# Eight clears of a spare buffer on GpSimd, once a pair, between the gathers of the last graph layer

**Profile.** One profiled execution on the slowest core, in us unless ns is written; L12 is line 12 of the kernel. 1 busy time (PEld: TensorE's weight loads), 2 busy tenths in 40 slices (PEclk: granted clock), 3 DMA queues, 4 the chain that ended last, 5 costly groups with the idle time before them and its releaser, 6 DMA issues.

```text
span 664.3 us, 6782 instructions
## 1 busy us (share of the span) xinstructions
PE 452.2 (68%) x2017; PEld 278.5 (42%) x2017; DVE 484.5 (73%) x1483; ACT 290.0 (44%) x335; POOL 338.3 (51%) x492
## 2 busy tenths in 40 slices
PE   4112199999999999999995389763365256339332
PEld 4112176444445565554454266642243144224211
DVE  2555726989893867993166675899988979897687
ACT  2665566456962542899523031122323222233223
POOL 6233230665562232652000755777777777777770
PEclk9555589999998999999999658866875676575665
DMA  8999985999993122599202131222222222221220
GB/s 321 399 427 425 425 311 200 368 410 410 398 317 95 67 89 74 221 396 426 94 16 68 49 100 53 53 51 59 59 52 59 59 54 59 59 59 52 64 60 16
DMA packets 29966, 115.83 MB, mean 174 GB/s; under 512 B 8492, under 2 KB 16902, under 8 KB 21158
## 3 DMA queue, kind: packets, MB, share of 16 engines
q1 hardware_dynamic: 19970, 76.84, 29.7%
q0 software_dynamic: 9952, 38.49, 18.6%
HBM read 111.15 MB, written 4.16 MB: 174 GB/s over the span
## 4 chain that ended last, share of the span: by engine, by line
PE 38%; POOL 25%; DMA 15%; issue 9%; DVE 9%; ACT 3%; SPq 1%; DVEq 0%; POOLq 0%
PE ps L123 36%; POOL G L969 19%; DMA ring<-in_adjT_dram 11%; POOL Go L969 5%; DMA rows<-in_adj_dram 2%; DVE agg L1995 1%; DVE G L1992 1%; ACT binT L1059 1%; PE ps L1351 1%; DVE G L1980 1%; PE ps L1360 1%; DVE I L1628 1%; DMA G<-near2f,WIX 1%; DVE st L1895 1%; ACT G L1212 0%
## 5 line engine op out<-in xcount | busy, mean ns | idle before, releaser
L969 POOL DMA_INDIRECT G<-near,IX x147 | 141.9, 965 | 44.8 <-issue 44.5
L123 PE MATMUL ps<-ring,hwu 128*128 128x512 f32 (+3 forms) x264 | 108.5, 562 | 0.0
L123 PE MATMUL ps<-ring,xT_s 128*128 128x512 f32 (+1 forms) x264 | 106.0, 545 | 0.0
L1628 DVE FIND_INDEX8 I<-V,rows 128x8 uint32<-128x452 f32 (+1 forms) x132 | 81.5, 621 | 0.0
L1638 DVE MAX8 V<-rows 128x8 f32<-128x452 f32 (+1 forms) x132 | 79.4, 614 | 0.8
L123 PE MATMUL ps<-E,M 128*128 128x273 f32 (+2 forms) x192 | 67.8, 525 | 17.3 <-DVE IO L1871 11.1
L123 PE MATMUL ps<-ident,agg 128*128 128x128 f32 (+1 forms) x44 | 13.9, 409 | 94.3 <-DVE agg L1995 93.3
L123 PEld LDWEIGHTS ps<-ring,hwu 128*128 128x128 f32 (+1 forms) x264 | 48.8, 194 | 59.1 <-issue 58.8
L1059 ACT ACTIVATE binT<-ring 128x2708 bf16<-128x2708 f32 (+2 forms) x22 | 52.7, 2407 | 32.2 <-DMA ring<-in_adjT_dram 32.2
L1074 ACT ACTIVATE binT<-ring 128x2708 bf16<-128x2708 f32 (+1 forms) x22 | 54.0, 2455 | 25.0 <-PE ps L123 23.4
L123 PEld LDWEIGHTS ps<-E,M 128*128 128x128 f32 x192 | 47.5, 272 | 36.2 <-issue 25.3
(11 more groups left out here) (267 smaller groups left out, 817.3 us busy)
## 6 DMA issues: line engine op xcount, KB each, us to landing
ring<-in_adjT_dram SPq DMA_DIRECT2D x46, 1354.0 KB, 19.2
rows<-in_adj_dram POOLq DMA_DIRECT2D x17, 1354.0 KB, 9.9
rows<-in_adj_dram SPq DMA_DIRECT2D x4, 1354.0 KB, 26.2
G<-near,IX POOLq DMA_INDIRECT x147, 2.6
xT_s<-in_xT_dram SPq DMA_DIRECT2D x1, 1354.0 KB, 6.2
out_dram<-yo SPq DMA_DIRECT2D x21, 64.0 KB
near2f<-hwu SPq DMA_DIRECT2D x5, 256.0 KB
near<-pd SPq DMA_DIRECT2D x4, 256.0 KB
```

Source lines behind the costliest of these rows:

```text
L123: return pe.matmul(dst, lhsT, rhs, start=start, stop=stop, skip_group_check=True)
L969: pool.indirect_dma_start(out=dst, out_offset=None, in_=table, in_offset=bass.IndirectOffsetOnAxis(ap=index, axis=0)).then_inc(signal, 16)
L1628: return dve.max_index(I64[0:rn(n), n % 2, 8 * s:8 * s + 8], V64[0:rn(n), n % 2, 8 * s:8 * s + 8], segment(n, s))
```

**Timings so far.**

| what | value |
|---|---|
| time, median of 3 runs | 665.62 us (665.48 to 666.82) |
| the profiled execution's own time | 666.06 us |
| its span in the trace | 664.3 us |
| VectorE busy | 484.5 us (73%) |
| TensorE busy | 452.2 us (68%) |
| GpSimd busy | 338.3 us (51%) |
| ScalarE busy | 290.0 us (44%) |
| chain that ended last | PE 38%, POOL 25%, DMA 15%, issue 9%, DVE 9% |
| in that chain: GpSimd's gathers into `G` and `Go` | 19% and 5% |

**Task.**

```python
s = node_feats @ msg_w[:, :D].T
d = node_feats @ msg_w[:, D:].T
messages = gelu(s[:, None, :] + d[None, :, :] + msg_b)
aggregated = einsum('ijd,ij->id', messages, adj)
combined = concatenate([node_feats, aggregated], axis=-1)
new_feats = combined @ upd_w.T + upd_b
h = gelu(new_feats) + node_feats
h = (h - mu(h)) / sqrt(var(h) + eps) * ln_w + ln_b
# and then, around every layer:
x = layernorm(x + h)
```

**Change tried.** Ahead of the seven gathers of each pair's first block (n even, so 11 times), after the wait for `v_agg`, GpSimd clears one half of a new buffer `spare` (two halves of 128 x 128 f32) eight times, the halves in turn. Each clear raises `o_look` by one and, from the third on, waits until the clear two before it is done. Nothing reads `spare`.

```diff
+REST = 8
...
+        spare = sb("spare", [P, 2, P])
...
             pool.wait_ge(s_n3, 16 * len(GROUPS2))
+            pauses = itertools.count()
+
+            def pause():
+
+                for _ in range(REST):
+                    k = next(pauses)
+                    if k >= 2:
+                        pool.wait_ge(o_look, 9 * NB + k - 1)
+                    pool.memset(spare[:, k % 2, :], 0.0).then_inc(o_look, 1)
+
             def gather_listed(g):
...
                     if n < LEAD3:
                         pool.wait_ge(c_d, len(GROUPS2))
                     else:
                         pool.wait_ge(v_agg, n - LEAD3 + 1)
+                    if n % 2 == 0:
+                        pause()
                     for k in range(TOP):
                         gather(G3[0:rn(n), n % QUEUE3, k, :], near3[:, :], IX[0:rn(n), n, k:k + 1], s_g[n % QUEUE3])
```

More of the change, by code:

```diff
@@ L1 @@
+import itertools
 from contextlib import ExitStack
```

**Effect.** Run time went up by 2.4%.

| | before | after |
|---|---|---|
| time, median | 666.47 us (10 runs, 662.04 to 667.55) | 682.10 us (10 runs, 676.64 to 686.69) |
| ratio after / before | | 1.0242, 95% interval 1.0208 to 1.0277 |
| profiled execution: time, span | 666.06, 664.3 us | 682.25, 680.5 us |
| GpSimd busy | 338.3 us | 354.2 us |
| VectorE busy | 484.5 us | 486.8 us |

The kernel became 15.6 us slower by the medians, 2.4%. Line 969 of before is line 972 of after, 1969 is 1984, 1980 is 1995, 1877 is 1892, 1925 is 1940.

What follows compares the result with a forecast made beforehand. The prediction took GpSimd's stream of gathers in the last layer to bound the kernel's end. It summed 665.6 us before, plus 13.2 for the clears, less 0.5 for slack, to 678.3 us, range 674.5 to 684.0.

Steps and rivals of the forecast that it cites:

- the stream is the bound, with under 1 us of slack: Last layer: GpSimd issues gathers back to back, held up by no engine; at most a microsecond to spare at the end.
- 38.4 us of issue time: GpSimd's idle time from 440 us on that is the 0.30 us of issue between two gathers.
- The 0.5 us taken off for slack: End of the last layer: up to 1 us of spare time ahead of the last list, entered as 0.5 us off.
- The price of eight clears: Each pair in GpSimd's stream: 8 x 0.14 = 1.1 us plus a 0.06 us tail, about 1.2 us.
- the term of 13.2 us: Last layer's gather stream: eight clears at about 1.2 us a pair, over 11 pairs, added to the kernel's time.
- The rival that would have kept the time at 665.6 us: The queue behind GpSimd sets the 1.24 us a gather, so clears run meanwhile; within 0.2% had chance 0.03.
- the first clears hiding in the 0.30 us of issue (675 us): Each set's first clears fit the issue time between gathers, leaving 0.9 us a pair; no separate chance given.
- every clear waiting out its own end (690 us): In each set every clear takes 0.28 us, making 2.2 us a pair; no separate chance given.

**Why the prediction was right, and which term it mis-sized.**

**The main cause.** GpSimd issues the last layer's 191 gathers back to back, the other engines finish 17 to 18 us behind the start of the last one, and the 88 clears were put into this stream, in 11 sets of eight. In the trace they take 17.0 us of it and lengthen it from 242.9 to 257.1 us, start of the first to start of the last gather. With the buffer kept and no clears the kernel took 666.2 us (ratio 0.9994); with all 88 clears moved into a 61 us wait of GpSimd earlier in the kernel, 667.1 us (1.0010); with 16 clears a pair instead of 8, 696.9 us (1.0435). The cost belongs to the clears and to their place in the stream, and it grows about in proportion to their number.

**That the stream is the bound, with under 1 us of slack: right.** It was read from GpSimd waiting for no other engine, from a wait of 0.24 us of VectorE for the last block, and from at most a microsecond ahead of the last list. The prediction counted 38.4 us of issue time and left out 11.0 us of the same kind ahead of the list gathers; the reading is the same with them. Before the change the chain that ended last left GpSimd's stream at 601 us and ran through VectorE's work on the last blocks, so near the end the two engines were all but level; that the stream bound it there too rests on the 0.24 us and on what came out. After the change GpSimd waited for nobody, VectorE's waits for block gathers rose from 13.0 to 25.2 us, and the chain stays in the stream to its last gather at 663.1 us. The 0.5 us taken off for slack is there: the last list gather's start was 4.1 us ahead of the operation that takes the list up before and 3.5 us after, and from that start to the end of the span it was 17.9 and 17.4 us.

**The price of eight clears: the mis-sized term.** It was right where VectorE leaves them alone and too small for six sets of eleven. Eight were put at 1.2 us, from clears 0.14 us apart at the kernel's start. A set alone takes 1.24 us, less 0.13 us that the next gather's issue time gives back, so 1.1 us. But five of the eleven sets took 1.87 us and one 1.45 us. That is the missed step: the rows at the start stand beside a few short clears of VectorE, which left GpSimd's at 0.20 us, and what VectorE does at the new place was not looked at. At the sets of 1.87 us VectorE's four tensor_scalar operations into the table `A`, 1.37 us together, had begun some 0.2 us before the clears, and at the set of 1.45 us 0.95 us before them. Where the clears began first, they took 1.24 or 1.25 us and those operations 1.73 to 2.25 instead of 1.37 us. The same clears ahead of the second block, where these operations mostly do not fall, took 1.24 or 1.25 us in ten sets of eleven, in both runs of it. So the term of 13.2 us was 17.0 us of clears less 1.5 us of issue time, 15.5 us; 1.3 us of it came back because fewer gathers took over 1.00 us (23 instead of 31; all gathers 186.0 to 184.7 us), which was not foreseen either. The stream grew by 14.2 us. That it came so near the 13.2 us is partly luck: the clears cost 3.8 us more than forecast, and 2.8 us came back in two places that the sum did not have.

**The sum.** Forecast 678.3 us in a range of 674.5 to 684.0, measured 682.1 us. Of the distance, about 1 us is that of the stream (14.2 against 13.2 us) and 0.9 us the kernel before, whose median over ten runs was 666.5 and not 665.6 us. The rest, about 2 us, lies ahead of the last layer, which the sum left unchanged: in the profiled execution the layer began 2.5 us later than before. In another profiled execution of the changed kernel it began at 403.2 us and not at 406.0, the stream was 257.6 us, and the span was 678.2 us. With the buffer kept and no clears it began at 402.6 us, which speaks against the buffer as the cause. The delay arose over 100 us ahead of the first clear: GpSimd's search for neighbours ended at 303.7 us before and at 306.2 us after, and the first clear began at 410.7 us. So no clear had run by then. Over all traces the last layer began at 402.6 to 403.8 us in the three kernels without clears in it and at 403.2 to 407.1 us in the five traces with them. That may be the spread of the earlier layers; why it is larger in most programs with the clears stays open.

**The rival that would have kept the time at 665.6 us** was that the queue behind GpSimd sets the pace of a gather, so that clears run while it works off its backlog. It is out: 8 more clears a pair lengthened the clears by 13.2 us and the stream by 13.9 us. Of the two misses in size that the prediction named, the first clears hiding in the 0.30 us of issue (675 us) happened to less than half: 0.13 us a set came back. The other, every clear waiting out its own end (690 us), did not come about: a set alone of 1.24 us is a clear every 0.15 us, not every 0.28.

**What is not settled.** Moved ahead of the second block, the clears were 3.2 and 4.2 us shorter in the traces, but the kernel took 678.1 us (ratio 1.0187) once and 679.7 us (1.0172) the second time, against 682.1 (1.0242) and 679.7 (1.0204) at the original place. The intervals overlap, so no gain is shown. In the second comparison the gathers together were 2.4 us longer at the new place, nearly all of it in single gathers of over 1.00 us, 27 instead of 21. The longest, 1.30 to 1.34 us instead of 0.94, are those that began 0.17 to 0.20 us behind VectorE's add into `msgo`, the list's messages: five against one. Whether VectorE causes them was not tried.

**What to carry to other kernels.**

Ask of an engine that looks half idle (GpSimd was 51% busy here) whether its one stream ends the kernel. Here it waited for no other engine and the others had under a microsecond to spare at the end, so clears of 0.15 us each cost the kernel about their full time, and the same clears in one of its long waits cost nothing that the runs could tell from zero. Take the price of an operation from rows at the place where it will stand, or look up what the neighbouring engine does there: GpSimd's clears cost half as much again beside VectorE's tensor_scalar operations.

**What the runs showed of the hardware that was not expected.**

- GpSimd, once started, kept its pace through a whole row of short instructions and not only through one. With 88 clears of GpSimd in one row, a VectorE copy of 128x22 f32 that began 0.15 us behind the first of them took 12.88 instead of 0.19 us and ended 0.04 us after the last. The Trainium skill, in "SBUF — State Buffer", section "Who interferes with whom", gives the lock for the length of one instruction, the other engine blocked; this trace agrees on who is blocked, and shows the block to last over all 88 instructions that followed each other without a gap.
- The other way round the effect was smaller: VectorE's four operations into `A`, begun first, kept their 1.37 us, and a set of eight clears behind them was stretched from 1.24 to 1.87 us. The two engines took turns there: four clears of 0.31 to 0.38 us beside the four operations, then four of 0.20 us.
- A gather that GpSimd began 0.17 to 0.20 us behind the start of VectorE's add into `msgo` (128x512 f32) took 1.30 to 1.34 us in all 19 such cases of the eight traces, where most gathers took 0.94 us. No run tests the cause.
- Behind a set of clears the next gather's idle time was 0.17 us instead of 0.30 us, and the first clear began right at the end of the gather before it: the 0.30 us belongs to a gather behind a gather.
